# Selective scan: du x B in PSUM, turned from a token-major product for every second state, and a head ordered by chunk

### What does this kernel compute?

```python
def _L2_attn_ref(x, w_in, b_in, w_conv, b_conv, w_x, w_dt, A_log, D, w_out):
    xr = x @ w_in + b_in
    xc, res = jnp.split(xr, 2, axis=-1)
    u = jax.nn.silu(_causal_conv(xc, w_conv, b_conv))      # four taps
    A = -jnp.exp(A_log)
    dt, B, C = jnp.split(u @ w_x, [DTR, DTR + N], axis=-1) # N = 16 states
    delta = jax.nn.softplus(dt @ w_dt)
    a = jnp.exp(delta[..., None] * A)
    bu = delta[..., None] * B[:, :, None, :] * u[..., None]
    # for each channel and state, over the tokens: h = a * h + bu
    y = jnp.einsum('bldn,bln->bld', hs, C) + u * D
    return y * jax.nn.silu(res) @ w_out
...
x = x + _L2_attn_ref(_layernorm(x, axis=-1), ...)
```

### What was edited?

For even states VectorE writes du x B straight into PSUM, two banks, and scans from there. For odd states the product is made elsewhere: du is turned once per round to token-major tiles (TensorE transposes, ScalarE copies), ScalarE scales each token tile by its B, which is then one number per partition, and TensorE turns the result back into the same two PSUM banks. `a` and `h` lose the zero column: the zero is now in `a` itself, at the first token of each sequence, so scans are 512 wide. In the head, convolution, SiLU and softplus go by chunks of channels in a new order; the logarithm takes `e` with a bias of 1 and no longer waits for VectorE's `u1` and `lost`; the first round's du is made by VectorE. Buffers are shared differently to make room.

```diff
-        self.cv = self.y, self.z = two()
-        self.e, self.u1 = two()
-        self.lost, self.log = self.e, self.u1
+        padded = [a.take(M * 2 * (self.TW - 1 + SEQ)) for _ in range(2)]
+        self.xc = [x.rearrange("p (m s t) -> p m s t", m=M, s=2) for x in padded]
+        self.cv = two()
+        self.e, self.log = two()
+        self.y, self.z = self.e, self.cv[1]
+        self.lost = wide()
...
-        self.scanned = 2 * (SEQ + 1)
-        self.a, self.bu, self.h = some(8, self.scanned), some(2, self.scanned), some(4, self.scanned)
-        self.hc, self.C = some(4), some(2)
+        self.a, self.h = some(8), some(4)
+        self.duB = [self.xnT, padded[0][:, 0:M * self.GROUP]]
+        self.hc = some(4)
+        self.C = [self.cv[0][:, k * self.GROUP:(k + 1) * self.GROUP] for k in range(2)]
...
-    HEAD, B_BANK, C_BANK, Y = (0, 1), 2, 3, ((4, 5), (6, 7))
+    BU, B_BANK, C_BANK, Y = (0, 1), 2, 3, ((4, 5), (6, 7))
     XIN, RES = ((0, 1), (6, 7)), ((2, 3), (4, 5))
-    PARAMETERS = XIN
-    LEAD = (("parameters", 0), ("high", 0), ("rest0", 0), ("lower1", 0), ("rest1", 0), ("step", 0), ("lower2", 0),
-            ("exp", 0), ("spread", 0), ("parameters", 1), ("plus1", 0), ("log", 0), ("high", 1), ("delta", 0),
-            ("product", 0), ("rest0", 1), ("step", 1), ("decay0", 0), ("lower1", 1), ("decay1", 0), ("rest1", 1),
-            ("lower2", 1))
-    WHEN = {"exp": 2, "plus1": 3, "log": 3, "delta": 4, "product": 5}
-    def tokens(self, x):
-        return x.rearrange("p (s t) -> p s t", s=2)[:, :, 0:SEQ]
+    PARAMETERS, BT, HEAD = XIN, (2, 3), Y
+    LEAD = (("conv0", 0), ("silu0", 0), ("conv1", 0), ("res", 0), ("silu1", 0), ("res", 1), ("low", 0), ("dt", 0),
+            ("parameters", 0), ("step", 0), ("conv0", 1), ("silu0", 1), ("high", 0), ("rest0", 0), ("lower1", 0),
+            ("conv1", 1), ("silu1", 1), ("table", 0), ("rest1", 0), ("lower2", 0), ("exp", 0), ("low", 1),
+            ("parameters", 1), ("dt", 1), ("high", 1), ("columns", 0), ("delta", 0), ("decay0", 0), ("columns", 1),
+            ("product", 0), ("spread", 0), ("turn", 0), ("scale1", 0))
+    WHEN = {"rest0": 0, "step": 0, "lower1": 1, "rest1": 2, "exp": 2, "lower2": 3, "delta": 4, "product": 5, "turn": 6}
...
+            def low():
+                for m in range(M):
+                    pe.wait_ge(self.u_ready.sem, self.u_ready.at(r, m))
+                    i = pe.matmul(c.bank(self.PARAMETERS[r][0])[0:self.DTR, :], w["w_dt_in"][:, m * self.DTR:(m + 1) * self.DTR],
+                                  chunk(self.u[parity], m), start=m == 0, stop=m == M - 1)
+                i.then_inc(self.dt_psum.sem, 1)
...
+            def columns():
+                pe.wait_ge(self.res_ready.sem, self.res_ready.at(0))
+                for k in range(self.GT):
                     for m in range(M):
-                        i = pe.matmul(c.bank(self.PARAMETERS[r][bank])[0:rows, :], w[name][:, m * rows:(m + 1) * rows],
-                                      self.u[parity][:, m * self.GROUP:(m + 1) * self.GROUP], start=m == 0, stop=m == M - 1)
-                i.then_inc(self.dt_psum.sem, 1)
+                        at = m * self.GROUP + k * P
+                        i = pe.matmul(c.bank(self.BT[r])[:, k * N:(k + 1) * N], self.u[parity][:, at:at + P],
+                                      w["w_bc"][:, m * self.ROWS:m * self.ROWS + N], start=k == 0 and m == 0,
+                                      stop=k == self.GT - 1 and m == M - 1)
+                i.then_inc(self.bt_psum.sem, 1)
...
+            def turn():
+                for m in range(M):
+                    pe.wait_ge(self.main_ready.sem, self.main_ready.at(r, m))
+                    pe.wait_ge(self.du_ready.sem, self.du_ready.at(r, m))
+                    for k in range(self.GT):
+                        at = m * self.GROUP + k * P
+                        i = pe.transpose(c.bank(self.HEAD[r][m])[:, k * P:(k + 1) * P], self.du[parity][:, at:at + P],
+                                         c.ident[:, :])
+                    i.then_inc(self.du_turned.sem, 1)
...
-            pe.wait_ge(self.bu_ready.sem, self.bu_ready.ago(r, M * n, 1))
-            pe.matmul(c.bank(self.B_BANK), self.select[:, n * P:(n + 1) * P], self.parts[parity], start=True,
-                      stop=True).then_inc(self.b_psum.sem, 1)
+                pe.wait_ge(self.bt_ready.sem, self.bt_ready.end(self.ROUNDS))
+            if n % 2 == 0:
+                pe.wait_ge(self.bu_ready.sem, self.bu_ready.ago(r, M * (n // 2), 1))
+                pe.matmul(c.bank(self.B_BANK), self.select[:, n * P:(n + 1) * P], self.parts[parity], start=True,
+                          stop=True).then_inc(self.b_psum.sem, 1)
...
+        def turn_back(r, parity, n, m):
+            j = n // 2
+            pe.wait_ge(self.scaled.sem, self.scaled.at(r, j))
+            pe.wait_ge(self.h_ready.sem, self.h_ready.at(r, M * (n - 1) + m))
+            for k in range(self.GT):
+                at = k * M * P + m * P
+                i = pe.transpose(c.bank(self.BU[m])[:, k * P:(k + 1) * P], self.duB[j % 2][:, at:at + P], c.ident[:, :])
+            i.then_inc(self.bu_turned.sem, 1)
...
-            if n:
-                sum_states(r, parity, n - 1)
+            for m in range(M):
+                if n % 2 == 0:
+                    turn_back(r, parity, n + 1, m)
+                if n:
+                    sum_state(r, parity, n - 1, m)
...
+                for m in range(M):
+                    act.wait_ge(self.abs_ready.sem, self.abs_ready.at(r, m))
+                    act.activation(chunk(self.e, m), chunk(self.e, m), ACT.Exp, scale=-1.0).then_inc(self.exp_ready.sem, 1)
+                    act.wait_ge(self.exp_ready.sem, self.exp_ready.at(r, m))
+                    act.activation(chunk(self.log, m), chunk(self.e, m), ACT.Ln, bias=self.one).then_inc(
+                        self.log_ready.sem, 1)
...
-            def log():
-                act.wait_ge(self.lost_ready.sem, self.lost_ready.at(r))
-                act.activation(self.log, self.u1, ACT.Ln).then_inc(self.log_ready.sem, 1)
...
+            def turn():
+                for m in range(M):
+                    act.wait_ge(self.du_turned.sem, self.du_turned.at(r, m))
+                    to = self.duT[parity].rearrange("p (k d) -> p k d", k=self.GT)[:, :, m * P:(m + 1) * P]
+                    act.activation(to, c.bank(self.HEAD[r][m]).rearrange("p (k d) -> p k d", k=self.GT), ACT.Copy).then_inc(
+                        self.duT_ready.sem, 1)
...
+        def scale(r, parity, n, tiles):
+            j = n // 2
+            act.wait_ge(self.duT_ready.sem, self.duT_ready.at(r))
+            act.wait_ge(self.bu_turned.sem, self.bu_turned.ago(r, M * j + M - 1, 2 * M))
+            for k in tiles:
+                at = k * M * P
+                i = act.activation(self.duB[j % 2][:, at:at + M * P], self.duT[parity][:, at:at + M * P], ACT.Copy,
+                                   scale=self.bT[parity][:, k * N + n:k * N + n + 1])
+            if tiles[-1] == self.GT - 1:
+                i.then_inc(self.scaled.sem, 1)
...
-                act.activation(self.tokens(self.a[k % 8]),
-                               chunk(self.delta[parity], m).rearrange("p (s t) -> p s t", s=2), ACT.Exp,
+                act.activation(by_seq(self.a[k % 8]), by_seq(chunk(self.delta[parity], m)), ACT.Exp,
...
+            if n == 0 and r == 0:
+                decay(r, parity, 1)
             if n + self.AHEAD < N:
                 decay(r, parity, n + self.AHEAD)
             elif not last:
                 decay(r + 1, 1 - parity, n + self.AHEAD - N)
+            if n % 2:
+                if n + 2 < N:
+                    scale(r, parity, n + 2, range(0, 2))
+                elif not last:
+                    scale(r + 1, 1 - parity, 1, range(0, 2))
+            elif n:
+                scale(r, parity, n + 1, range(2, 4))
+            elif r:
+                scale(r, parity, 1, range(2, 4))
...
-                pool.tensor_tensor(by_seq(self.hc[k % 4]), self.tokens(self.h[k % 4]), by_seq(self.C[n % 2]),
-                                   ALU.mult).then_inc(
+                pool.tensor_tensor(self.hc[k % 4], self.h[k % 4], self.C[n % 2], ALU.mult).then_inc(
...
+                plus1(0)
+                lose(0)
+                plus1(1)
+                main(0)
+                less(0)
+                if r == 0:
+                    product(0)
+                lose(1)
+                main(1)
+                less(1)
+                if r == 0:
+                    product(1)
...
-            dve.wait_ge(self.b_psum.sem, self.b_psum.at(r, n))
-            for m in range(M):
-                dve.wait_ge(self.h_ready.sem, self.h_ready.ago(r, M * n + m, M))
-                dve.tensor_tensor(self.tokens(self.bu[m]), seqs(chunk(self.du[parity], m)), seqs(c.bank(self.B_BANK)),
-                                  ALU.mult).then_inc(
-                    self.bu_ready.sem, 1)
```

(186 more changed lines are left out.)

62 lines of the change are left out of this document (23 added, 39 removed).

### What did one profiled run look like?

One profiled execution on the slowest core, in us unless ns is written; L12 is line 12 of the kernel. 1 busy time (PEld: TensorE's weight loads), 2 busy tenths in 40 slices (PEclk: granted clock), 3 DMA queues, 4 the chain that ended last, 5 costly groups with the idle time before them and its releaser, 6 DMA issues. The chain is left out here.

```text
span 1090.2 us, 14460 instructions; the slowest of 8 cores (1071.2 to 1090.2 us)
## 1 busy us (share of the span) xinstructions
PE 904.9 (83%) x4470; PEld 615.7 (56%) x4470; DVE 736.8 (68%) x1880; ACT 549.6 (50%) x1337; POOL 382.8 (35%) x482
## 2 busy tenths in 40 slices
PE   5999687887878769998888986666769998999888
PEld 3666465665656656666666841222326895666577
DVE  5777677777777746777647376999994425477642
ACT  2566477777777733666313136434330151577633
POOL 1444334434344331455112023677672124310020
PEclk9999799999999988999999777787786799589989
DMA  9100000000000000000000000000004000000000
GB/s 274 39 1 2 0 1 30 29 31 4 26 30 30 1 1 1 1 1 1 1 1 1 1 1 0 0 1 0 0 1 154 0 2 1 1 2 2 2 1 20
DMA packets 6556, 18.91 MB, mean 17 GB/s; under 512 B 336, under 2 KB 4688, under 8 KB 6352
## 3 DMA queue, kind: packets, MB, share of 16 engines
q1 hardware_dynamic: 6480, 17.98, 5.0%
HBM read 17.46 MB, written 0.52 MB: 16 GB/s over the span
## 5 line engine op out<-in xcount | busy, mean ns | idle before, releaser
L444 POOL TENSOR_TENSOR residual<-residual,arena 128x512 f32<-128x512 f32 x64 | 82.0, 1286 | 118.8 <-ACT arena L430 71.8
L1953 POOL TENSOR_TENSOR arena<-arena 128x512 f32<-128x512 f32 x64 | 102.5, 1622 | 43.6 <-ACT arena L1914 24.3
L2040 DVE TENSOR_TENSOR_SCAN arena<-arena 128x514 f32<-128x514 f32 x64 | 100.8, 1614 | 0.0
L857 POOL TENSOR_TENSOR arena<-arena 128x256 f32<-128x256 f32 x64 | 46.5, 726 | 120.6 <-ACT arena L820 57.2
L392 PEld LDWEIGHTS banks<-arena 128*128 128x128 f32 x512 | 66.4, 191 | 33.6 <-DVE arena L519 21.5
L1808 PE MATMUL banks<-arena,ident 128*128 128x512 f32 x128 | 82.3, 776 | 3.5 <-POOL arena L1953 3.5
L240 POOL TENSOR_SCALAR norm<-norm 128x4 f32<-128x4 f32 (+1 forms) x26 | 6.0, 232 | 212.9 <-DVE norm L220 212.7
L505 DVE TENSOR_SCALAR arena<-banks,w_l_ffn 128x512 f32<-128x512 f32 x64 | 48.0, 750 | 42.5 <-PE banks L383 42.5
L754 PE MATMUL banks<-arena 128*128 128x256 f32 x256 | 62.2, 386 | 17.3 <-ACT arena L814 17.3
L421 ACT ACTIVATE arena<-arena 128x512 f32<-128x512 f32 x64 | 40.3, 629 | 67.3 <-DVE arena L505 67.3
L430 ACT ACTIVATE arena<-banks,arena 128x128 f32<-128x128 f32 x256 | 71.9, 364 | 1.6 <-PE banks L392 1.6
(11 more groups left out here) (309 smaller groups left out, 2196.2 us busy)
## 6 DMA issues: line engine op xcount, KB each, us to landing
arena<-in_l_blocks SPq DMA_DIRECT2D x8, 774.5 KB, 4.7
arena<-in_l_experts SPq DMA_DIRECT2D x1, 4096.0 KB, 15.7
arena<-in_l_experts SPq DMA_DIRECT2D x1, 1920.0 KB, 14.9
w_l_attn<-in_l_attn SPq DMA_DIRECT2D x1, 770.0 KB, 16.5
w_l_ffn<-in_l_ffn SPq DMA_DIRECT2D x1, 769.0 KB, 16.1
arena<-in_l_experts SPq DMA_DIRECT2D x1, 768.0 KB, 9.0
w_l_attn<-in_l_attn SPq DMA_DIRECT2D x1, 712.0 KB, 14.3
residual<-in_x SPq DMA_DIRECT2D x1, 512.0 KB, 5.2
```

The source lines that it names most:

```text
L444: pool.tensor_tensor(self.x(n), self.x(n), self.y[self.buffer(e, n)], ALU.add).then_inc(self.done.sem, 1)
L1953: pool.tensor_tensor(by_seq(self.hc[k % 4]), self.tokens(self.h[k % 4]), by_seq(self.C[n % 2]), ALU.mult).then_inc(self.hc_ready.sem, 1)
L2040: dve.tensor_tensor_scan(self.h[k % 4], self.a[k % 8], self.bu[m], 0.0, ALU.mult, ALU.add).then_inc(self.h_ready.sem, 1)
```

### How fast was the old version?

| | |
|---|---|
| median of 2 runs | 1096.7 us (1093.32 to 1100.07) |
| the profiled execution | 1092.0 us; span of its slowest core 1090.2 us |
| busy over the span | TensorE 904.9 us, VectorE 736.8 us, ScalarE 549.6 us, GpSimd 382.8 us |
| the layer's head, 647 to 673 us | VectorE 14.22 of 26.00 us busy, ScalarE 15.85 |
| the layer's core, 673 to 817 us | VectorE 143.86 of 144.00 us busy, TensorE 95.16, GpSimd 102.62, ScalarE 58.37 |
| granted TensorE clock in stretches of 9 us of that core | 0.52 to 1.00 of full speed |
| ScalarE, per state | one copy of C at 597 ns (median), two decays at 712 ns |

### What did the forecast say?

VectorE was taken to bound the layer's core, and TensorE after the change. Savings of 29 us in the core and 6 less 2 in the head made 33 us, so 1064 us, between 1045 and 1086.

### What happened to the run time?

The edit saved 3.2% of the run time.

The changed kernel takes 1061.26 us (median of 12 runs) beside 1094.04 us for the kernel before in the same runs: a ratio of 0.9683, 95% interval 0.9635 to 0.9732. The forecast was 1064 us.

The account below looks back on a forecast made before the run.

Parts of the forecast that it names:

- The collision: Layer's core: scan and GpSimd's product, both in the arena, stretch to about 2.0 us; a PSUM operand frees the scan.
- VectorE's own pace: Layer's core: VectorE would need 1.25 + 4 x 1.2 = 6.0 us per pair, 3.0 per state.
- TensorE's pace: Layer's core: transposes 2.0, sums 3.8 and three spreads make 6.4 us per pair, 3.2 per state, 3.4 with a wait.
- the core's sum: Layer's core: at 3.4 us per state, 32 states save 32 x 0.9 = 29 us.
- The head: Ahead of and between the states: 6 us won from the logarithm's wait, first du and order, 2 given to the first turn.
- the halved products: Layer's core: half of VectorE's products with B go away, 1.25 us per pair of states.
- The argument given for that: Against a clock near half: TensorE will be busier, and its clock was high in the busy stretches.
- the rival: Core: granted clock stays near half, TensorE bounds a state at over 5 us, 1115 us; slower was given 0.05.
- The rival of scans that still collide: Core: scans still collide with GpSimd, 3.8 us per state, 1080 us; within 2% was given 0.23.

### Why was the prediction right, and where it was not?

**The main cause.** Most of the gain comes from the operands that were moved to PSUM: the scan's second operand is now read from there. Before, VectorE was busy for 144.1 of the 144.2 us of the layer's core (first to last scan), and 100.8 us of that were scans of 1613 ns on average, some of 3.3 us, though one alone takes 1.2. With every product still made by VectorE but put in PSUM, and the rest of the change kept, the scans take 1204 ns and 74.4 us in all, and the core takes 119.6 us: 24.6 of the 35.0 us by which the layer became shorter on core 4 (185.9 before, 150.9 with the whole change, 152.8 in that run). With half of the products simply left out of the kernel before, scans grew to 1827 ns, the core kept 138.4 us, and no gain shows in the times (1.0048, interval 0.997 to 1.013). With the changed kernel's even states reading SBUF again, their scans took 1523 ns on average and the others 1202 ns in the same run, all of one width. The kernel before with nothing but the operand moved was not run.

**The collision was read rightly.** The prediction saw that a scan of two SBUF tiles is stretched when GpSimd multiplies, that the product with one operand in PSUM never is, and inferred that the scan would be free with one operand in PSUM. Its slowest instance fell from 3305 to 1223 ns. The Trainium skill, page "SBUF — State Buffer", section "SBUF: two separate sides", states that VectorE and GpSimd share a port pair under an exclusive lock, and that a VectorE operation with two SBUF inputs contends for it against a GpSimd operation that reads SBUF. The traces agree, with 1.2 us for scans that read one SBUF tile and up to 3.3 for those that read two, and with a scan of the kernel before that started 0.08 us after a product of GpSimd and ended 1.08 us after the product's end.

**VectorE's own pace was right.** 3.0 us per state was forecast if nothing else held it; 2.97 was measured in steady states.

**TensorE's pace was wrong.** The step "eight transposes per pair of states at 0.25 us, 2.0 us, so TensorE needs 6.4 us per pair and sets 3.2 us per state, with a wait 3.4" fails. In a steady pair of 5.94 us TensorE was busy for 5.18, beside VectorE's 5.86. A turn of four transposes takes 0.60 us at the full clock, 0.15 each. The 0.25 was taken from the transposes of this layer's normalised tiles, 2.0 us for 8 at a granted clock of 0.97. Each of those waits for a tile of its own from VectorE, which made four in 1.12 us, so their busy time was not their pace. The same trace had a better measure, eight matmuls of this shape in a row that wait for nobody, at a granted clock of 1.00:

```profile
631.74 1.06 PE L181 MATMUL banks<-ident 128*128 128x128 f32 x8
```

With 1.2 instead of 2.0 us for the turns, TensorE fits beneath VectorE, and steady states went at VectorE's pace.

**An error the other way nearly cancelled it.** 32 states at 2.97 instead of 4.31 us would save 43 us; the core became 29.7 us shorter, against 29 forecast. The 13 us between are almost all idle time of VectorE that was put at nothing: 0.1 us before, 12.0 after. The trace of the changed kernel has 11.2 of these 12.0 us in waits for TensorE. For 5.0 us of them, one wait at the start of the core and one in the middle of the first round, TensorE itself waited for ScalarE, which had the copies of the turned du, the copy of C, decays and the scaling to do at once. 2.8 us are one wait for a spread of B that stood behind four matmuls of the second head, at a granted clock of 0.50. The other 3.4 us are five short waits. With the scaling left out, the first kind nearly went and 4.3 us came back; the 2.8 us stayed. So the core's sum came out right by luck, by two errors, one in the pace and one in the idle time.

**The head was right in its net, 4 us, less so in its terms.** The stretch ahead of the first scan fell from 32.8 to 28.8 us. Without the token-major path, and so without the first turn, it took 26.3 us on core 4, but with TensorE's clock at 0.89 there instead of 0.80 or 0.81. On core 5 of the same run, at 0.81, it took 27.8. At like clocks about 5 us are won and 1 is given back, where 6 and 2 were forecast. Which part of the new order in the head wins the 5 us was not isolated.

**What was missed in the split.** The prediction counted the halved products as about half of VectorE's relief. They take 15.8 us off VectorE (118.3 busy in the core without the token-major path, 102.5 with it), but 10.7 us come back as idle time and 2.5 ahead of the core, and another 0.7 behind it: 1.9 us net in the layer on core 4. On the eight cores the net is 1.7 to 4.4 us, and 3.5 against the core whose clock in the head was the same. The times allow from nothing to about 2% for that part, since their intervals meet (0.967 to 0.987 without it, 0.9635 to 0.9732 with it).

**The rivals.** TensorE's clock did not stay at half: the core's mean was 0.91 of full speed, so mostly the upper of its two levels, where it was 0.81 before. The argument given for that does not hold, though: the clock was not reliably high in the busy stretches of the kernel before. Of its stretches of 9 us, the one with the most TensorE work (7.93 us) had 0.62, and one with 4.65 us had 1.00. The price of the rival was also not what its terms give: 3.8 us of sums and 2.0 of turns are 5.8 us per state, so about 1140 us and not 1115; with the turns as measured at a clock of 0.50 (eight transposes in 1.91 us, so 1.0 us per state) they are 4.8 us before the spreads. The rival of scans that still collide did not happen in any scan.

### What carries over to other kernels?

When VectorE and GpSimd are both busy, look at the minimum and the median of each group's durations: a minimum of 1.2 us beside a mean of 1.6 says that time is lost to the other engine, not to work. Move one input of the operation that is stretched to PSUM before taking work away; taking work away from such a pair may only give the collision more room: here 20 us of products left out made the layer 5 to 7 us shorter, and the kernel's time showed nothing. Before the cost of an operation is taken from a trace, see whether it waited for its input there: the transposes that came one by one showed 0.25 us each, those in a row 0.15 or less. Work shifted to another engine should be priced in the stretches where that engine and the ones behind it are full, here the start of the core and the second head, as well as in the steady state.

### What did the runs show of the hardware that was not expected?

- Removing 32 undisturbed products of 0.67 us from VectorE made its 64 scans slower, from 1613 to 1827 ns on average, and GpSimd's products from 1621 to 1868 ns. Scans and GpSimd's products then alternate: in the middle of a pair of states one or the other ended every 0.9 to 1.1 us in turn, and four of each took 7.33 and 7.21 us, although undisturbed ones take 1.2 and 1.1 us each.
- GpSimd's product has a minimum of 1082 ns in the kernel before and 1254 ns after. Both are 128x512; before, it read `h` as two rows of 256 with a gap, after as one row of 512. With scans from SBUF beside it the 512-wide form has a minimum of 1251 ns too, so the neighbour is not the cause; the form was not isolated.
- The granted clock of the core was 0.91 both with TensorE busy for 80% of it (the change) and for 70% (the token-major path undone), and 0.81 at 66% before: over whole cores the clock did not simply follow the busy share.
